# A counting sort of graph edges into 196 packed bins of 64 sources in place of 98 padded blocks of 128

## What was changed

Sources are split in 196 bins of 64, and the slot table is packed: a bin starts right where the last ended, so it has 1664 tiles and no blank rows. Four tiles of it (a quad) reach over at most two neighbouring bins, so their sum is one accumulated matmul group of four and two additions of 64 partitions each. The ranks and totals in the slots stage are over 196 bins, and the rank result takes two banks of PSUM and is one buffer instead of two. The padding rows' fill, with its DMAs, goes. Both sum stages now run 104 turns of 16 tiles with a lag of eight. The shift by 10 that gives the high digit is as it was; the low digit has 16 values, so that 13 highs cover 196 bins.

```diff
-TRIPLE = 3
-GROUPS = 6
-FIRST_LAG = 2 * SLOTS
-COLLECT_TURN = SLOTS * QUAD
-LAST_LAG = 11
-COLLECT_TURNS = 108
-LOWS = 8
+LOWS = 16
+LAG = 2 * SLOTS
-        self.slot_tab = dram(nc, "slot_tab", (SLOT_TILES * P, ROW))
+        self.slot_tab = dram(nc, "slot_tab", (EDGES_PAD, ROW))
...
 # stage_places
-            for i in range(spare.shape[0]):
-                sp.dma_start(spare[i], fill[:, 0:SPARE_ROWS, :].rearrange("p r c -> p (r c)")).then_inc(spared, 16)
-            for i in range(FILL_PARTS):
-                pool.indirect_dma_start(table, bass.IndirectOffsetOnAxis(ap=fill_idx[0:BLOCKS, i:i + 1], axis=0),
-                                        fill[0:BLOCKS].rearrange("p r c -> p (r c)"), None).then_inc(filled, 16)
...
-            then(dve.tensor_scalar(padded[:], total_ps[:, 0:BLOCKS], P - 1 + 0.25, None, ALU.add))
...
+            then(dve.tensor_copy(total[:], total_ps[:, 0:HALVES]))
+            then(dve.tensor_tensor_scan(end[:], ones_f[:], total[:], 0.0, ALU.mult, ALU.add))
+            then(dve.tensor_tensor(cols.base[:, 0], end[:], total[:], ALU.subtract))
...
 # stage_slots
-        hot = sc.sb("hot", [P, SLOTS, QUAD, BLOCKS], BF16)
+        hot = sc.sb("hot", [P, SLOTS, QUAD, HALVES], BF16)
-        rank_ps = [sc.ps(f"rank_ps{i}", (P, QUAD, BLOCKS)) for i in range(2)]
+        rank_ps = sc.ps("rank_ps", (P, 2, 512))
...
-                wait(pe, *freed(based_set, k, 2, it))
-                pe.matmul(rank_ps[k % 2][:], before[:], hot[:, k], start=True, stop=False)
-                for u in range(1, QUAD):
-                    pe.matmul(rank_ps[k % 2][:, u:QUAD], ones[:], hot[:, k, 0:QUAD - u], start=False,
-                              stop=(u == QUAD - 1))
+                wait(pe, *freed(based_set, k, 1, it))
+                ranks = rank_ps[:, :, 0:2 * HALVES].rearrange("p a (b c) -> p a b c", b=2)
+                pe.matmul(ranks[:, 0], before[:], hot[:, k, 0:2], start=True, stop=False)
+                pe.matmul(ranks[:, 1], before[:], hot[:, k, 2:4], start=True, stop=False)
+                pe.matmul(ranks[:, 0, 1], ones[:], hot[:, k, 0], start=False, stop=True)
+                pe.matmul(ranks[:, 1], ones[:], hot[:, k, 0:2], start=False, stop=False)
+                pe.matmul(ranks[:, 1], ones[:], hot[:, k, 1:3], start=False, stop=False)
+                pe.matmul(ranks[:, 1, 1], ones[:], hot[:, k, 0], start=False, stop=True)
                 for u in range(QUAD):
                     ins = pe.matmul(total_ps[k % 2][:], ones[:], hot[:, k, u], start=(u == 0), stop=(u == QUAD - 1))
...
-                    ins = dve.scalar_tensor_tensor(out=junk[:, u], in0=sh.iota[:, 0:BLOCKS],
-                                                   scalar=cols.block[:, quad_tile(it, 0, k, u)],
-                                                   in1=based[:, u, :], op0=ALU.is_equal, op1=ALU.mult,
+                    ins = dve.scalar_tensor_tensor(out=junk[:, u], in0=sh.bins[:],
+                                                   scalar=cols.bin[:, quad_tile(it, 0, k, u)],
+                                                   in1=based[:, u // 2, u % 2], op0=ALU.is_equal, op1=ALU.mult,
                                                    accum_out=slot[:, k, u:u + 1])
...
 # stage_sums
-                for u in range(TRIPLE):
-                    ins = pe.matmul(slot_ps[g % 3][:, u, :], slot_hot[:, g % 3, u, :],
-                                    slots[:, g // per_half, g % per_half * TRIPLE + u, :], start=True, stop=True)
+                for u in range(QUAD):
+                    ins = pe.matmul(slot_ps[k % 2][:, 0:ROW], slot_hot[:, k, u, :], slots[:, k // 2, k % 2 * QUAD + u, :],
+                                    start=(u == 0), stop=(u == QUAD - 1))
...
-                dve.tensor_tensor(to, to, slot_ps[g % 3][:, u, :], ALU.add).then_inc(slot_added[g * TRIPLE + u], 1)
+                to = out_sum[0:HALF, bass.ds(low, 1), :].rearrange("p o c -> p (o c)")
+                dve.tensor_tensor(to, to, slot_ps[k % 2][0:HALF, 0:ROW], ALU.add).then_inc(slot_low_added[k], 1)
...
+                to = out_sum[HALF:P, bass.ds(high, 1), :].rearrange("p o c -> p (o c)")
+                dve.tensor_tensor(to, to, slot_ps[k % 2][HALF:P, 0:ROW], ALU.add).then_inc(slot_added[k], 1)
...
 # stage_collect
-            run_turns(pool, turns, COLLECT_TURNS)
+            run_turns(pool, turns)
...
-                    ins = pe.matmul(sum_ps[k][:, u, :], hot[:, k, u, :], rows[:, k, u, :], start=True, stop=True)
+                    ins = pe.matmul(sum_ps[k][:], hot[:, k, u, :], rows[:, k, u, :], start=(u == 0),
+                                    stop=(u == QUAD - 1))
```

More of the change, by code:

```diff
@@ L46 @@
 ROW = D + 4
-TRIPLE = 3
-GROUPS = 6
[L49 to L56, removed]
+PAIR = 2 * QUAD
 OCT = 8
@@ L413, in _ @@
             pool.memset(sh.ident[:], 0.0).then_inc(made, 1)
-            pool.iota(iota_i[:], [[1, P]], base=0, channel_multiplier=0).then_inc(made, 1)
+            pool.iota(iota_i[:], [[1, HALVES]], base=0, channel_multiplier=0).then_inc(made, 1)
             pool.iota(lane_i[:], [[0, 1]], base=0, channel_multiplier=1).then_inc(made, 1)
@@ L634, in __init__, with bins_hot @@
     def __init__(self, scope):
-        self.block = scope.sb("block", [P, TILES])
-        self.block_b = scope.sb("block_b", [P, TILES], BF16)
+        self.bin = scope.sb("bin", [P, TILES])
+        self.bin_b = scope.sb("bin_b", [P, TILES], BF16)
         self.tail = scope.sb("tail", [P, TILES, 2])
[L638 to L644, removed]
+        self.base = scope.sb("base", [P, 2, HALVES])
+def bins_hot(dve, sh, cols, to, it, d, k):
+    return dve.tensor_tensor(to, sh.bins_b[:, None, :].to_broadcast([P, QUAD, HALVES]),
+                             cols.bin_b[:, quad_tiles(it, d, k), None].to_broadcast([P, QUAD, HALVES]),
                              ALU.is_equal)
@@ L661, in stage_places @@
         ones_13 = sc.sb("ones_13", [HIGHS, P])
[L662 to L670, removed]
-        worst = sc.sb("worst", [1, 1])
[L672 to L677, removed]
+        total = sc.sb("total", [P, HALVES])
+        ones_f = sc.sb("ones_f", [P, HALVES])
+        end = sc.sb("end", [P, HALVES])
+        bound = sc.sb("bound", [1, BLOCKS])
+        over = sc.sb("over", [1, BLOCKS])
+        worst = sc.sb("worst", [1, 1])
+        end_col = sc.sb("end_col", [BLOCKS, 2])
+        place_no = sc.sb("place_no", [P, 2, QUADS], I32)
+        passed = sc.sb("passed", [BLOCKS, 2, 2, QUADS], BF16)
+        reached = sc.sb("reached", [1, 2, QUADS], I32)
+        past = sc.sb("past", [1, 2, QUADS], I32)
+        spread = sc.sb("spread", [1, QUADS])
         pairs_ps = sc.ps("pairs_ps", (P, OCTET, LOWS))
@@ L702, in _ @@
         def _(pool):
-            pool.memset(fill[:], 0.0).then_inc(numbered, 1)
-            pool.iota(tile_no[:], [[1, SLOT_TILES]], base=0, channel_multiplier=0).then_inc(numbered, 1)
             pool.iota(edge_i[:], [[P, TILES]], base=0, channel_multiplier=1).then_inc(numbered, 1)
[L706 to L711, removed]
-            for i in range(FILL_PARTS):
-                pool.indirect_dma_start(table, bass.IndirectOffsetOnAxis(ap=fill_idx[0:BLOCKS, i:i + 1], axis=0),
-                                        fill[0:BLOCKS].rearrange("p r c -> p (r c)"), None).then_inc(filled, 16)
+            pool.iota(place_no[:], [[QUAD * P - 1, 2], [QUAD * P, QUADS]], base=0, channel_multiplier=0).then_inc(numbered, 1)
         @block.tensor
         def _(pe):
-            pe.wait_ge(ready, 5)
+            pe.wait_ge(ready, 4)
             def turns(it, last):
@@ L740, in _ @@
                 .then_inc(totalled, 1)
-            pe.wait_ge(vec, 5)
-            pe.matmul(end_ps[0:BLOCKS, 0:1], end[0:1, :], one[:], start=True, stop=True).then_inc(end_turned, 1)
+            pe.wait_ge(vec, 2)
+            for i in range(2):
+                ins = pe.matmul(end_ps[0:BLOCKS, i:i + 1], end[0:1, i * BLOCKS:(i + 1) * BLOCKS], one[:], start=True,
+                                stop=True)
+            ins.then_inc(end_turned, 1)
             pe.wait_ge(passed_set, 1)
-            for i in range(4):
-                ins = pe.matmul(passed_ps[i][0:1, 0:PART], ones[0:BLOCKS, 0:1], passed[0:BLOCKS, i * PART:(i + 1) * PART],
-                                start=True, stop=True)
+            for j in range(2):
+                for i in range(2):
+                    ins = pe.matmul(passed_ps[0:1, j, 0:QUADS], ones[0:BLOCKS, 0:1], passed[:, i, j, :], start=(i == 0),
+                                    stop=(i == 1))
             ins.then_inc(ranked, 1)
@@ L798, in then @@
                 dve.wait_ge(vec, n[0])
-            dve.wait_ge(ready, 5)
+            dve.wait_ge(ready, 4)
             dve.wait_ge(totalled, 1)
-            then(dve.tensor_scalar(padded[:], total_ps[:, 0:BLOCKS], P - 1 + 0.25, None, ALU.add))
[L803 to L813, removed]
@@ L814, in _ @@
-            then(dve.tensor_tensor(over[:], end[0:1, None, :].to_broadcast([1, 2, BLOCKS]), bound[:], ALU.is_gt))
```

(164 more changed lines are left out.)

170 lines of the change are left out of this document (65 added, 105 removed).

## What the kernel has to compute

```python
agg_s2d = mean_aggregate(x[src], dst)     # sorted by dst: sums need no scatter
agg_d2s = mean_aggregate(x[dst], src)     # by src: needs the edges in order of source
x = layernorm(x + x @ W_self + b_self + 0.5 * (agg_s2d @ W_s2d + b_s2d) + 0.5 * (agg_d2s @ W_d2s + b_d2s))
# attention over edges: q[src] . k[tgt] + edge_attr @ Wc, softmax over tgt
messages = probs[:, :, None] * v[tgt]
out = zeros_like(x).at[src].add(messages) # by src again
x = layernorm(x + ffn(layernorm(x + out @ Wo + bo)))
```

## Where the time went without the edit

| what | value |
|---|---|
| median of three runs | 8911.83 us |
| profiled execution: its own time, span | 8895.11 us, 8893.5 us |
| busy PE, PEld, DVE | 5630.9, 4749.7, 5149.7 us |
| busy ACT, POOL | 1932.5, 6563.7 us |
| mean granted TensorE clock | 0.712 of full speed |
| places (histogram and loads) | span start to about 140 us |
| slots, scatter of 1664 tiles | to about 2300 us |
| sums, gather of 1664 tiles | to about 4445 us |
| attention, gather of 1664 tiles | to about 6640 us |
| collect, gather of 1728 tiles | to the end; GpSimd's last DMA is issued at about 8853 us |

### Profiler output for the unedited kernel

One profiled execution on the slowest core, in us unless ns is written; L12 is line 12 of the kernel. 1 busy time (PEld: TensorE's weight loads), 2 busy tenths in 40 slices (PEclk: granted clock), 3 DMA queues, 4 the chain that ended last, 5 costly groups with the idle time before them and its releaser, 6 DMA issues. The chain is left out here.

```text
span 8893.5 us, 140317 instructions
## 1 busy us (share of the span) xinstructions
PE 5630.9 (63%) x27941; PEld 4749.7 (53%) x27942; DVE 5149.7 (58%) x17393; ACT 1932.5 (22%) x6326; POOL 6563.7 (74%) x6743
## 2 busy tenths in 40 slices
PE   3777777777467777777755555555554555555555
PEld 3776676767455655555534444344433455555454
DVE  5555555555555555555357767777673555555554
ACT  0111111111245555555411111111110111011111
POOL 2777777777677777777767777777767777777776
PEclk6667667666688898889677777778875555555666
DMA  7444454445344455545356666666652222222222
GB/s 190 132 132 132 132 133 132 132 132 133 100 124 134 132 135 135 134 135 134 99 128 157 155 156 158 159 157 156 158 144 53 57 58 58 57 58 58 58 58 50
DMA packets 1179160, 1052.56 MB, mean 118 GB/s; under 512 B 293988, under 2 KB 1016120, under 8 KB 1178312
## 3 DMA queue, kind: packets, MB, share of 16 engines
q1 hardware_dynamic: 963031, 601.02, 26.7%
q0 software_dynamic: 216064, 450.86, 19.3%
HBM read 762.42 MB, written 288.84 MB: 118 GB/s over the span
## 5 line engine op out<-in xcount | busy, mean ns | idle before, releaser
L2196 POOL DMA_INDIRECT d_rows<-messages,d_idx x1728 | 1678.8, 972 | 549.3 <-issue 478.1
L894 POOL DMA_INDIRECT slot_tab<-p_rows,p_slot_idx x1664 | 1634.9, 982 | 521.2 <-issue 435.1
L1852 POOL DMA_INDIRECT b_qs<-q_tab,b_gat_idx x1664 | 1626.3, 977 | 511.3 <-issue 451.7
L1193 POOL DMA_INDIRECT a_xs<-x,a_gat_idx x1664 | 1605.9, 965 | 534.3 <-issue 473.6
L2217 PE MATMUL d_sum_ps<-d_rows,d_hot 128*128 128x128 f32 x3456 | 813.3, 411 | 831.5 <-DMA d_rows<-messages,d_idx 730.1
L1870 PE MATMUL b_kv_ps<-b_win,b_hot_t 128*128 128x256 f32 x3328 | 1113.1, 504 | 170.8 <-DVE b_hot_t L1983 160.2
L2217 PEld LDWEIGHTS d_sum_ps<-d_rows,d_hot 128*128 128x128 f32 x3456 | 715.2, 306 | 918.6 <-DVE s_work L2322 470.8
L2322 DVE TENSOR_TENSOR s_work<-s_work,d_sum_ps 128x128 f32 x1728 | 495.5, 287 | 1001.0 <-PE d_sum_ps L2217 762.6
L1870 PEld LDWEIGHTS b_kv_ps<-b_win,b_hot_t 128*128 128x128 f32 x3328 | 849.2, 264 | 380.0 <-DVE b_hot_t L1983 181.8
L622 PE MATMUL p_curv_ps<-p_wc,p_attr_t 128*128 128x8 f32 x3328 | 605.4, 310 | 454.4 <-DVE p_curv L628 453.4
L622 PEld LDWEIGHTS p_curv_ps<-p_wc,p_attr_t 128*128 128x128 f32 x3328 | 589.1, 266 | 528.1 <-issue 525.2
(11 more groups left out here) (240 smaller groups left out, 8993.8 us busy)
## 6 DMA issues: line engine op xcount, KB each, us to landing
a_slots<-slot_tab SPq DMA_DIRECT2D x196, 594.0 KB
p_attr_t<-edge_attr SPq DMA_DIRECT2D x416, 256.0 KB, 2.9
messages<-b_message SPq DMA_DIRECT2D x416, 256.0 KB, 2.6
p_rel<-rel_rows SPq DMA_DIRECT2D x416, 128.0 KB, 3.5
b_rel<-rel_rows SPq DMA_DIRECT2D x416, 128.0 KB, 4.0
b_win<-kv_win SPq DMA_DIRECT2D x416, 128.0 KB, 3.9
d_rows<-messages,d_idx POOLq DMA_INDIRECT x1728, 2.6
slot_tab<-p_rows,p_slot_idx POOLq DMA_INDIRECT x1664
```

Of the source, the lines that this page charges most:

```text
L894: pool.indirect_dma_start(sh.slot_tab, bass.IndirectOffsetOnAxis(ap=slot_idx[:, k, u:u + 1], axis=0), rows[:, k, u, :], None).then_inc(sca ...
L1193: pool.indirect_dma_start(xs[:, k, u, 0:D], None, x, bass.IndirectOffsetOnAxis(ap=gat_idx[:, k, u:u + 1], axis=0)).then_inc(gathered[k], 16)
L1852: pool.indirect_dma_start(qs[:, k % 4, u, :], None, sh.q_tab, bass.IndirectOffsetOnAxis(ap=gat_idx[:, k % 4, u:u + 1], axis=0)).then_inc(g ...
L2196: pool.indirect_dma_start(rows[:, k, u, :], None, sh.messages, bass.IndirectOffsetOnAxis(ap=idx[:, k, u:u + 1], axis=0)).then_inc(gathered ...
```

## Measured

New time over old: 0.9979, so close to no change.

The changed kernel takes 8893.94 us (median of nine runs, 8884.76 to 8906.21) against 8912.19 us of the kernel before on the same chip (nine runs, 8909.02 to 8918.94). The ratio is 0.9979, 95% interval 0.9969 to 0.9988: faster by 18 us, where 80 us were forecast.

What follows compares the result with a forecast made beforehand. GpSimd, issuing indirect DMAs back to back, was taken to pace every long stage. 8911.8 - 75 (collect) - 15 (places) + 10 (slots) gave about 8832 us, 8 in 10 between 8800 and 8900.

Steps and rivals of the forecast that it cites:

- 10 us for jitter: Slots stage: the only cost put on it, 10 us added, since VectorE's and TensorE's new work was taken to fit.
- VectorE's new work: Slots stage: four operations double, 1274 columns more, 1.35 us a quad on 2.9 busy of 5.1; it fits.
- TensorE's new work: Slots stage: 1372 columns more, 0.75 us a quad on about 4.0, 4.8 of 5.1; just fits at clock 0.65.
- The strongest counter-case: Slots stage: TensorE at 1.2 GHz sets the pace, quad 5.9 us for 5.1, end near 9155 us; slower: 0.08.
- The single buffer for the rank result: Slots stage: ties a quad's rank to VectorE's sum of the one before, which comes early in VectorE's turn.
- 64 fewer gathers in collect: Collect stage: 1728 gathers become 1664, saving 82 us, of which 75 us stay after one more node pass.
- one more node pass: After the last sums: five node passes run for four, costing some 7 us.
- The fill and the spare tiles: Places, 110 to 140 us: they go, some 30 us, against perhaps 15 us longer histogram and chain; 15 us gained.
- Fewer additions in the sums stage: Sums stage: fewer VectorE additions and matmuls, but its 1664 gathers stay, so nothing is gained.

## Afterwards

### Why the prediction was wrong

The forecast was a gain of 80 us, from 8912 to 8832 us; measured were 8893.94 us, a gain of 18 us. The direction was right and the time lies within the range of 8800 to 8900 us, but the size is off by more than a factor of four. The step that failed is the price of the slots stage: 10 us for jitter, where the profiled executions show 102 us. That the time still came out faster, and within the range, is in part luck: the stretches before the first scatter, of the last gathers and behind them turned out some 34 us better than forecast.

**The main cause.** The slots stage is paced by GpSimd, which issues 1664 indirect DMAs that scatter rows (below: scatters) back to back. The prediction held the length of one scatter for fixed and asked only whether VectorE and TensorE still finish a quad (four tiles) in GpSimd's 5.1 us. They do. But the change also doubled a compare on VectorE, which makes the one-hot of the bins, from 392 to 784 columns and from 0.56 to 0.97 us, with both operands in SBUF. A scatter that starts while it runs, more than 0.15 us before its end, takes 1.20 to 1.72 us instead of 0.96 and ends some 0.83 us after the compare. The mean scatter grew from 982 to 1044 ns, 103 us over the stage. With the compare's bin numbers read from PSUM (and both operands in f32) the scatters fell to 979 ns and the kernel took 8776.7 us, ratio 0.9857; with both operands in f32 but in SBUF each scatter that met the compare was held as long as before. With only the compare widened in the kernel before, the scatters rose to 1049 ns and it took 9002.7 us, ratio 1.0114. These settle it from both sides.

**How much is the compare's.** On the timelines from 400 to 2000 us almost every lengthened scatter can be put down to the operation of VectorE that ended 0.83 us before it. Spread over all scatters there, the compare's share is 15 ns before and 60 ns after, 45 of some 60 ns more. A second share, 2 ns before and 13 ns after, is that of the picks, the four operations a quad that read each edge's slot out of the ranks: they too read only SBUF, and their columns were doubled from 98 to 196.

**Why double the columns cost more than double.** An estimate: with one scatter every 1.28 us, a compare of length L is met by L / 1.28 of them, and each waits L / 2 in the mean, so a quad waits L² / 2.56. That is 0.12 us for 0.56 and 0.37 us for 0.97, or 31 and 92 ns a scatter: 61 ns more. That this is so near the 62 ns measured is in part chance. The estimate is too high for the compare, for which the timelines count 15 and 60 ns, since a scatter that starts in the compare's last 0.13 us is not lengthened; and it leaves the picks out. What holds is the form: double the length, four times the wait. It also says that short pieces are cheap: the same compare in four pieces brought the scatters to 996 ns and the kernel to 8794.1 us, though VectorE was busy with it for longer.

The Trainium skill describes such a lock, in "SBUF — State Buffer", section "SBUF: two separate sides": VectorE and GpSimd share a pair of ports; whichever starts first has it for its whole instruction, and a VectorE instruction with two SBUF inputs contends with a GpSimd instruction that reads SBUF. By that rule the long compare stalls the scatters, if they count as instructions that read SBUF, and one operand in PSUM frees them; the traces agree, with 1.373 us against 0.962 us for scatters that meet the compare. That a GpSimd instruction holds VectorE back in turn does not show here: 221 compares that started while a scatter was running took 0.96 or 0.97 us, like the others.

**VectorE's new work, forecast as 1.35 us a quad, fitting into the slack.** Right. It went from 126.3 us for 43 quads to 176.5 us for 41.5 quads, 2.94 to 4.25 us a quad, and the idle time before the scatters grew by no more than 2.3 us (521.2 and 523.5 us in all). This right answer hid the question that mattered: what else the busy engine holds while it runs.

**TensorE's new work, forecast as 0.75 us a quad at an unchanged clock.** Too much, without consequence. Busy time went from 4.0 to 4.2 us a quad, while the granted clock rose from 0.65 to 0.78 of full speed and the matmuls that expand x[dst], which the change left alone, got shorter, from 390 to 349 ns in the mean. The strongest counter-case, with TensorE at 1.2 GHz pacing the stage and 9155 us, did not come; its 5.9 us a quad was worked out from no row. The single buffer for the rank result, where there were two, cost nothing that can be seen: in no run did the idle time before the scatters change by more than 3 us in all.

**64 fewer gathers in collect, forecast as -82 us and -75 after one more node pass.** Right and a little short: the stretch to the last gather fell by 96.3 us. 64 at 1.28 us are 82, and 1664 that are 10 ns shorter (962 for 972 ns) are 17 us more. Why they are shorter was not tried. What follows the last gather took 37.1 us for 40.0; the extra pass, put at 7 us from no row, did not show.

**The fill and the spare tiles, forecast as -15 us.** Right in kind, -24.3 us: the first scatter came at 137.8 us for 162.0. The reading behind it was a little wide: from 120 to 130 us no engine worked in the kernel before, but from 110 to 120 us GpSimd was busy for 4.6 us with the fill's own DMAs. In the kernel after, VectorE is busy for 7.5 us from 110 to 120 us. The two lines are this window before and after: length, busy (instructions) of TensorE, its weight loads, VectorE, ScalarE and GpSimd, granted clock, DMA share, GB/s.

```profile
110.00:120.00 10.00, 0.00 (x0) 0.00 (x0) 0.00 (x0) 0.00 (x0) 4.63 (x5) 0.50 1.06 399
```

```profile
110.00:120.00 10.00, 2.37 (x8) 1.08 (x8) 7.54 (x19) 0.00 (x0) 0.00 (x0) 0.50 0.00 0
```

**Fewer additions in the sums stage bring nothing.** Right: VectorE fell from 132.4 to 100.6 us of 222, and the gathers kept their pace, 174 in 222 us for 175. The 9 us in this stage and 12 us in the attention stage, whose code did not change, are 5 and 7 ns on each gather. They are not steady: in the profiled executions of the three kernels that differ from the changed one only in the compare, the attention stage took 2 to 6 us more than before and the sums stage 3 to 16. Their cause is open.

The terms put together: with the slots stage at +102 instead of +10 us, the forecast of -80 would have read +12; the other terms were some 34 us better than their forecast, and sums and attention 21 us worse. That adds up to nothing gained, as the two profiled executions have it; the timed medians have a gain of 18 us.

### What to carry to other kernels

Where an engine paces a stage back to back, its instruction's length is a quantity that the others can change: compare its mean with its undisturbed length (0.96 us here) and look on the timeline at what runs during the longer ones, before work is added to an engine that "has slack". Long VectorE instructions with both operands in SBUF are to be kept out of stages that GpSimd's indirect DMAs pace: one operand in PSUM took the compare's stall away here (109 us), and cutting the instruction in four took most of it (90 us). A free bank of PSUM that holds a constant can be worth more than the constant's place in SBUF.

### What the runs showed of the hardware

- A compare of 784 columns takes the same 0.97 us with both operands in SBUF as bf16, both in SBUF as f32, or one in PSUM; only its effect on GpSimd differs. A scatter that starts inside it, more than 0.15 us before its end, takes 1.20 us or more in the first two cases (165 of 165 and 169 of 169 scatters) and 0.96 us in the third (190 of 190).
- A lengthened scatter ends 0.83 to 0.85 us after the compare, whenever it started; undisturbed it takes 0.96 us. It is as if it were held after its first tenth of a microsecond.
- Other operations of VectorE that read only SBUF do the same, and are cheap because they are short. The picks (196 columns, 0.42 us) lengthen the scatters that start 0.1 to 0.25 us into them, to 1.16 us at most; the one-hot of the window (512 columns in 0.50 us, one tensor and one value per partition from SBUF) to 1.22 us at most. These scatters too end 0.82 to 0.85 us after the operation, as in the two lines below, of the changed kernel. The addition that writes p_based (784 columns, 0.97 us), with one operand in PSUM, held none of 207 scatters that started inside it in the same stretch of the changed kernel (400 to 2000 us), at least 0.05 us after its start and 0.15 us before its end.

```profile
1014.62 0.49 DVE L933 TENSOR_SCALAR p_hot_t<-p_rel,lane 128x512 f32<-128x512 bf16 x1
...
1014.79 1.16 POOL L862 DMA_INDIRECT slot_tab<-p_rows,p_slot_idx  x1 [0.30 <-DVE p_slot_idx L959]
```

- TensorE's granted clock in the slots stage rose from 0.65 to 0.78 when each quad brought 1372 more columns, so that its busy time hardly moved.
